# Three items of the first layer's step table moved by one position each

**Profiler page.** The page is one execution under the profiler, slowest core; times in us unless marked ns, Lnnn a source line. Parts: engine busy times, 40 slices in busy tenths (PEclk is TensorE's granted clock), DMA queues, the critical chain, the costliest instruction groups (busy, mean ns, idle before and its releaser), DMA issues. The chain is left out here.

```text
span 1177.3 us, 37307 instructions
## 1 busy us (share of the span) xinstructions
PE 1130.8 (96%) x13132; PEld 809.7 (69%) x13132; DVE 951.7 (81%) x2399; ACT 815.6 (69%) x1793; POOL 588.3 (50%) x1131
## 2 busy tenths in 40 slices
PE   3899999999999999999999999999999999999995
PEld 2456677677777767777666677777777777777664
DVE  4878888888888888888886778888889889898653
ACT  2278767777777777777677666777777777777572
POOL 4423233232323323233333666787787777777562
PEclk9899999999999999999999999999999999999897
DMA  5765443534334343443434334545445455554300
GB/s 146 217 154 142 104 103 87 117 88 104 97 91 112 87 111 84 104 102 87 108 78 106 80 96 97 124 118 122 118 116 126 112 129 128 122 121 117 91 17 18
DMA packets 113707, 126.06 MB, mean 107 GB/s; under 512 B 15697, under 2 KB 103922, under 8 KB 104306
## 3 DMA queue, kind: packets, MB, share of 16 engines
q1 hardware_dynamic: 113090, 123.41, 43.3%
q10 hardware_dynamic: 432, 0.27, 0.1%
HBM read 84.32 MB, written 37.75 MB: 104 GB/s over the span
## 5 line engine op out<-in xcount | busy, mean ns | idle before, releaser
L600 ACT ACTIVATE probs<-b 128x512 f32<-128x512 f32 x896 | 530.0, 597 | 276.0 <-PE b L1104 271.6
L790 DVE TENSOR_REDUCE negmax<-a 128x2 f32<-128x512 f32 (+1 forms) x896 | 599.9, 682 | 124.1 <-PE a L1081 116.3
L1081 PE MATMUL a<-kstack,qstack 72*128 72x256 bf16 (+1 forms) x2048 | 353.3, 265 | 13.8 <-DMA kstack<-parts_scratch 9.5
L1104 PE MATMUL b<-qstack,kstack 75*128 75x256 bf16 (+1 forms) x2048 | 345.3, 260 | 2.2 <-ACT probs L600 1.8
L1081 PEld LDWEIGHTS a<-kstack,qstack 72*128 72x128 bf16 x2048 | 174.7, 99 | 123.5 <-DVE negmax L790 48.8
L1127 PE MATMUL o<-probs,vpad 128*32 128x256 f32 (+1 forms) x4096 | 246.7, 358 | 2.1 <-POOL probs L468 2.1
L468 POOL TENSOR_SCALAR_AFFINE_SELECT probs<-probs 128x256 f32<-128x256 f32 (+1 forms) x384 | 184.4, 488 | 76.6 <-ACT probs L600 72.9
L1104 PEld LDWEIGHTS b<-qstack,kstack 75*128 75x128 bf16 x2048 | 182.6, 98 | 27.6 <-ACT probs L600 5.3
L479 POOL TENSOR_TENSOR resid<-qk,parts 128x512 f32<-128x512 f32 x64 | 76.6, 1196 | 188.8 <-ACT parts L649 188.5
L1127 PEld LDWEIGHTS o<-probs,vpad 128*32 128x32 f32 x4096 | 109.3, 109 | 81.0 <-issue 16.0
L1078 PE MATMUL a<-mask,ident_bf 128*128 128x256 bf16 (+1 forms) x384 | 120.2, 313 | 2.0 <-DMA kstack<-parts_scratch 1.9
(11 more groups left out here) (137 smaller groups left out, 1683.9 us busy)
## 6 DMA issues: line engine op xcount, KB each, us to landing
qstack<-parts_scratch SPq DMA_DIRECT2D x192, 192.0 KB
kstack<-parts_scratch SPq DMA_DIRECT2D x192, 192.0 KB
parts_scratch<-parts SPq DMA_DIRECT2D x64, 384.0 KB, 2.6
parts_scratch<-parts SPq DMA_DIRECT2D x64, 128.0 KB, 2.5
out_dram<-x_sb SPq DMA_DIRECT2D x32, 128.0 KB, 6.9
x_sb<-in_x_dram SPq DMA_DIRECT2D x7, 512.0 KB, 4.2
qstack<-maxT SPq DMA_DIRECT2D x64, 24.0 KB
w_late<-in_w_late_dram SPq DMA_DIRECT2D x2, 672.5 KB, 5.7
```

What stands on the lines that cost most here:

```text
L600: nc.scalar.activation(probs[:, layer.probs_at(it.n, c), :], bank_b[c % 2][:, :], ACT.Exp)\
L790: nc.vector.tensor_reduce(out=negmax[:, it.n % 2, qt, heads[0]:heads[-1] + 1], in_=bank_a[c % 2][:, :].rearrange("p (h k) -> p h k", k=key ...
L1081: mm = nc.tensor.matmul(ps[:, i * keys:(i + 1) * keys], qstack[0:KROWS, it.n, h * T + qt * P:h * T + qt * P + P], kstack[0:KROWS, it.n, h ...
L1104: mm = nc.tensor.matmul(bank_b[c % 2][:, i * nq:(i + 1) * nq], kstack[0:KROWS + MROWS, it.n, h * T + kt * P:h * T + kt * P + P], qstack[0: ...
```

**Starting point.**

- median of 3 runs: 1180.8 us (1180.73 to 1181.2)
- profiled execution: 1179.01 us, span 1177.3 us
- TensorE (PE) busy: 1130.8 us, 96% of the span
- VectorE (DVE) busy: 951.7 us, 81%
- ScalarE (ACT) busy: 815.6 us, 69%
- GpSimd (POOL) busy: 588.3 us, 50%
- mean granted TensorE clock: 0.987

**Computes.**

```
base   = x @ W_base + b_base
h      = relu(x @ Wd1[e] + bd1[e])                 # all 8 experts e
recon  = h @ Wd2[e] + bd2[e]
losses = mean((recon - x) ** 2, axis=(tokens, features))
idx    = argmin(losses)                            # one expert per sequence
a      = relu(x @ Wa_down[idx] + ba_down[idx])
out    = base + a @ Wa_up[idx] + ba_up[idx]
```

**Change tried.** In the first row of the table (the steps of the first layer) the loss matmuls (F_LOSS) go from position 5 to 6, VectorE's choice of the expert (F_EXPERT) from 6 to 7, and the down projection with the chosen weights (F_DOWN) from 15 to 14. The same instructions run, with the same operands and waits; their places in the programs of TensorE and VectorE change.

```diff
 AT = (
-    dict(F_GRAM=2, TX=1, LAST_PV=2, F_TX=3, QK=4, TMAX=5, F_LOSS=5, TOUT=7, F_UP=8, TBACK=10,
-         F_H=11, Y=12, V=13, F_DOWN=15, PV_AFTER=3, M_KR=None, M_TX=None, M_V=None,
-         STATS=2, F_MOMENTS=3, CENTRE=4, COSINES=6, ROPE_SUM=7, F_EXPERT=6, DIVIDE=8, F_UPDATE=9,
+    dict(F_GRAM=2, TX=1, LAST_PV=2, F_TX=3, QK=4, TMAX=5, F_LOSS=6, TOUT=7, F_UP=8, TBACK=10,
+         F_H=11, Y=12, V=13, F_DOWN=14, PV_AFTER=3, M_KR=None, M_TX=None, M_V=None,
+         STATS=2, F_MOMENTS=3, CENTRE=4, COSINES=6, ROPE_SUM=7, F_EXPERT=7, DIVIDE=8, F_UPDATE=9,
```

**Forecast.** TensorE was taken as the limit of first-layer steps; 0.15 + 0.1 - 0.1 gave 0.15 us for each of 28 steps, 4 us slower: 1184.5 us, range 1175 to 1193.

**Effect.** About level: a run takes 0.28% more time than it did.

| | before | after |
|---|---|---|
| median | 1180.1 us (21 runs) | 1182.64 us (21 runs) |
| ratio to before | | 1.0028, 95% interval 1.0017 to 1.0039 |
| span of the profiled execution | 1177.3 us | 1180.7 us |
| PE busy | 1130.8 us | 1127.6 us |
| DVE busy | 951.7 us | 947.9 us |

A forecast was written before the change was run, and what follows sets the result against it.

The forecast's parts named there:

- the three mechanisms: Transpose waiting for bank m0 (0.15 us a step), up projection for mt (0.1 us), down projection saving a width change (0.1 us).
- TensorE is the limit in these steps: First-layer steps: TensorE's pieces follow without a named wait, about 18.5 us a step; gaps opened or closed set the change.
- The transpose of the maxima: Without losses ahead, ready at about 365.02, but ScalarE has read bank m0 only at 365.10; 0.15 us a step lost.
- The losses then cost their full time behind the value matmuls: Moved behind position 6's value matmuls, the losses cost their time again; before, they filled 0.23 us ahead of the transpose.
- the opposite case: TensorE saves both width changes, at losses and down projection, about 0.3 us a step, without waits: 1173 us; faster: chance 0.30.
- VectorE frees bank mt too late for the up projection: Choice comes behind chunk 7's maxima; its first instruction frees mt about when the up projection wants it: 0.1 us a step.
- The down projection right behind the value matmuls gains 0.1 us: Behind position 14's value matmuls, also narrower than the array, one change of width falls away: 0.1 us a step gained.

**Why the prediction was right.**

A score chunk is a piece of 512 columns of attention scores, two of which TensorE computes at each position of a step; m0 and mt are result banks that many small pieces share.

The change was forecast to cost 0.15 us in each of the 28 steps that hold the moved pieces, about 4 us. It cost 0.104 us in a steady step (mean of 20, from one start of the same matmul to the next), 2.93 us in the 28 steps, and 3.3 us by the ratio of times. The main cause is VectorE's choice of the expert: moved alone, it lengthened the step from 18.640 to 18.715 us, the 28 steps by 2.58 us and the time by 0.32%. In a steady step all of that is the up projection, which starts 0.07 us later because its bank mt comes free too late. The losses added less. Behind the two moves stands one thing, that a piece was moved to where a shared bank is not free at once. With both made and the down projection left, the step was 18.758 us; the down projection moved alone left the time where it was.

The direction and the three mechanisms were right. That the sum came so near was in part luck, as two terms were mis-sized and their errors went opposite ways. Over the 28 steps, each line being the difference that one more move made:

| move | forecast | measured | in a steady step |
|---|---|---|---|
| choice of the expert | +2.8 us | +2.58 us | +0.075 us |
| losses, on top of it | +4.2 us | +1.04 us | +0.043 us |
| down projection, on top of both | -2.8 us | -0.69 us | -0.014 us |
| whole change | +4.2 us | +2.93 us | +0.104 us |

The range, 1175 to 1193 us, was not worked out from these terms and is over five times as wide as the effect, so that the time fell into it says little.

The lines of the table add up by the way they are made; the check on them is the down projection moved alone, -0.79 us and -0.017 us a step.

- **TensorE is the limit in these steps, and the sum is one over its gaps.** This held. Where the step length changed, start-to-start distances on TensorE changed by as much, although VectorE was idle for 0.97 us in the middle of the step.
- **The transpose of the maxima, no longer preceded by the losses, waits for ScalarE to leave bank m0: 0.15 us forecast.** It waits 0.17 us: it starts 0.48 us behind the score chunk ahead of it, against 0.31 us for a narrow piece that need not wait. With the whole change and ScalarE's read one position earlier the distance fell to 0.32 us and the step by 0.157 us.
- **The losses then cost their full time behind the value matmuls.** This term was mis-sized. They add 0.11 us there (1.12 us from the value matmuls to the next score chunk, against 1.01 without the losses), where ahead of the transpose they had taken 0.23. Behind the value matmuls, which are 32 columns wide, the 1-column losses start after 0.89 us, while a full-width chunk starts after 1.00: as it seems, the change of width is paid once for both. The forecast gave this saving only to the opposite case. So the losses' move, with the choice moved already, cost 0.043 us a step (18.758 against 18.715), not 0.15. Between the starts of a full-width chunk and a narrow piece there are 0.31 us, against 0.22 between full-width ones. The Trainium skill, TensorEngine Tiling (Array Packing), section Key Properties, says that changing the tiling mode drains TensorE. The trace fits this; it does not show in which mode a matmul ran.
- **VectorE frees bank mt too late for the up projection: 0.1 us forecast.** With the choice moved alone, VectorE ended its read of mt at 371.46, the weights of the up projection were loaded from 371.58, 0.07 us later than behind a free bank, and the step grew by 0.075 us. VectorE also fell back, by about 0.5 us at the next chunk's maxima (they began 5.18 us into the step and not 4.71), where 0.8 was forecast. In a steady step it caught up at no cost. In the first of the 28 steps it did not: there TensorE waited 0.84 us for VectorE's maxima and not 0.40, and the step grew by 0.41 us. The last four steps, which have other waits as well, grew by 0.45 us together; where was not followed. So the 28 steps came near the forecast, though not by 28 equal waits.
- **The down projection right behind the value matmuls gains 0.1 us.** This term was mis-sized too. The gain is there at that place: moved alone, it won 0.10 us by the next step's first score chunk. The forecast ended there. The projection now stands ahead of score chunk 15, so VectorE gets that chunk 0.57 us later, and its maxima run in one burst of four instead of one and three. TensorE waits for the bank of the first of them. In a steady step 0.017 us is left of the gain.
- **The opposite case** was that both changes of width are saved and neither wait appears. The savings appeared, the waits too. Without the wait for m0 the whole change came out at 18.587 us a step, 0.053 less than before, but its time (ratio 0.9997, interval 0.9976 to 1.0019) does not show it.

What stays open is whether start-up adds to the 2.93 us. In the traces of the four kernels with the choice moved, the 28 steps begin 1.9 to 3.5 us later than before, and in that with the down projection alone at the same time. The choice is first made after that, and each kernel has one trace, so this can be chance. Added to the steps it would give 4.9 us for the whole change, a little above its interval (2.0 to 4.6), and 2.5 us for the kernel with the early read of m0, again a little above (-2.8 to 2.2).

**What to carry to other kernels.**

When a small piece is moved in a packed schedule, look first at what stood behind it: a piece can cover the wait of its successor for a shared bank, and that wait appears when the piece goes away. Put narrow matmuls beside other narrow ones, but follow the chunk that is displaced to the engine that reads it, and on to the bank that TensorE wants back. Where a change is worth 0.1 us in a step, the start-to-start length of a steady step separates its parts; the times of twelve executions leave an interval of 0.2% (2.5 us) to either side, wider than two of the three parts. Then add up all the steps and not the steady ones alone: here the first step grew four times as much as a steady one, and the last four hardly at all.

**What the runs showed of the hardware.**

Going from a full-width chunk to a piece of 48, 64 or 1 columns put 0.31 to 0.32 us between two starts that are 0.22 apart among full-width pieces. From the value matmuls of 32 columns to a piece of 64 columns it took 1.00 us, just as to full width, but to a piece of 1 column only 0.89. So 32 and 1 behave as one width here, 32 and 64 as two; no run varied the width alone.

At the start of an execution TensorE's matmul pairs fell from 0.63 to 0.38 us at about 61 us before and with the down projection moved alone, at about 65 us after the change and with the choice moved alone, and between 67 and 70 us with the losses and the choice moved and with m0 read early. That is 1.9 to 3.5 us of difference ahead of the first moved instruction. The granted clock shows this only in the trace of before (0.50, the level of 1.2 GHz, from 52 to 60 us, with TensorE busy all the time from 54 us on, then 1.00, which is 2.4 GHz); in the trace after it says 1.00 in the same stretch, while the pairs took 0.63 us.
